# Ranks from one comparison per pair of keys with column counts on TensorE, and a causal convolution made of diagonal products on TensorE

**Profile.** How to read it: one execution, slowest core, us unless ns; L and a number is a source line. 1 busy time by engine, 2 the same in 40 slices (tenths; PEclk the granted TensorE clock), 3 DMA queues, 4 the chain that set the end, 5 groups by cost and what they waited for, 6 DMA issues and landing times. The chain is left out here.

```text
span 6175.9 us, 57108 instructions
## 1 busy us (share of the span) xinstructions
PE 3263.4 (53%) x16944; PEld 1939.1 (31%) x16944; DVE 3571.2 (58%) x7215; ACT 1003.4 (16%) x2962; POOL 3353.6 (54%) x3365
## 2 busy tenths in 40 slices
PE   3882223577777777777745555334333344343443
PEld 3761111333333333333324444222222222222222
DVE  2877997699999999999958888300000000000015
ACT  1000000233333333333312222000000000000002
POOL 1663444756656565655621110377777777777740
PEclk7665555788878888887768888766666666666676
DMA  4332323433333333333321111233333333333331
GB/s 134 90 106 88 82 79 92 116 89 96 95 90 96 88 96 90 95 93 88 96 63 35 38 35 34 65 103 103 103 103 102 103 104 104 103 103 103 103 98 67
DMA packets 296907, 551.11 MB, mean 89 GB/s; under 512 B 110761, under 2 KB 170263, under 8 KB 296140
## 3 DMA queue, kind: packets, MB, share of 16 engines
q0 software_dynamic: 163328, 427.37, 25.0%
q1 hardware_dynamic: 133288, 120.32, 7.2%
HBM read 508.33 MB, written 38.98 MB: 89 GB/s over the span
## 5 line engine op out<-in xcount | busy, mean ns | idle before, releaser
L636 POOL DMA_INDIRECT loc_rows<-proj_rows,loc_src x1568 | 1560.7, 995 | 1160.4 <-PE loc_psA L728 601.5
L1281 POOL DMA_INDIRECT gcn_rows<-x_scaled_rows,gcn_src x1568 | 1525.8, 973 | 606.4 <-issue 606.1
L1317 PE MATMUL gcn_psA<-gcn_rows,gcn_sel 128*48 128x256 f32 x3136 | 684.5, 616 | 1232.6 <-issue 1192.6
L1368 DVE TENSOR_TENSOR sums<-sums,gcn_psT 128x96 f32 x196 | 49.9, 255 | 1845.9 <-PE gcn_psT L1304 1845.9
L1317 PEld LDWEIGHTS gcn_psA<-gcn_rows,gcn_sel 128*48 128x48 f32 x3136 | 334.7, 196 | 1472.1 <-issue 1472.1
L728 PE MATMUL loc_psA<-loc_rows,loc_sel 128*48 128x261 f32 x3136 | 566.3, 523 | 359.7 <-DVE loc_rows L1062 356.9
L1130 DVE TENSOR_TENSOR_SCAN loc_h<-loc_decay,loc_state,loc_psB 128x250 f32<-128x250 f32 x800 | 542.3, 719 | 42.3 <-issue 37.0
L765 PE MATMUL loc_psY<-loc_hc,ident 128*128 128x500 f32 x800 | 506.5, 721 | 17.4 <-DVE loc_hc L1181 17.1
L728 PEld LDWEIGHTS loc_psA<-loc_rows,loc_sel 128*48 128x48 f32 x3136 | 248.0, 165 | 671.7 <-DVE loc_rows L1062 439.8
L1062 DVE TENSOR_TENSOR loc_rows<-loc_rows,loc_psw 128x2048 f32<-128x2048 f32 x196 | 446.8, 2280 | 9.5 <-ACT loc_rows L872 8.8
L1335 ACT COPY gcn_part<-gcn_psA 112x256 f32<-112x256 f32 x196 | 73.0, 372 | 1958.9 <-PE gcn_psA L1317 1958.9
(11 more groups left out here) (250 smaller groups left out, 5309.0 us busy)
## 6 DMA issues: line engine op xcount, KB each, us to landing
loc_dstrow<-dst_sel_d SPq DMA_DIRECT2D x392, 96.0 KB
loc_rows<-proj_rows,loc_src POOLq DMA_INDIRECT x1568
gcn_rows<-x_scaled_rows,gcn_src POOLq DMA_INDIRECT x1568
proj_rows<-tab_rows SPq DMA_DIRECT2D x10, 634.8 KB
loc_tscore<-target_scores SPq DMA_DIRECT2D x392, 2.2 KB
tab_xt<-xT_d SPq DMA_DIRECT2D x10, 625.0 KB
loc_xrows<-x_d SPq DMA_DIRECT2D x10, 625.0 KB
loc_xr<-ordered_rows SPq DMA_DIRECT2D x25, 250.0 KB
```

Source lines behind the costliest of these rows:

```text
L636: pool.indirect_dma_start(rows[:, s % SLOTS, k, 0:ROW], None, S.proj, bass.IndirectOffsetOnAxis(ap=src[:, s * KB + k:s * KB + k + 1], axis ...
L1281: pool.indirect_dma_start(rows[:, s % SLOTS, k, :], None, S.x1d, bass.IndirectOffsetOnAxis(ap=src[:, s * KB + k:s * KB + k + 1], axis=0)). ...
L1317: last = nc.tensor.matmul(lane, sel[:, s % 4, k], rows[:, s % SLOTS, k], start=(k < 2), stop=(k >= KB - 2))
```

**Old kernel.**

| what | value |
| --- | --- |
| median of the runs | 6170.77 us |
| profiled execution: its own time, its span | 6177.77 us, 6175.9 us |
| busy PE, DVE, ACT, POOL in the span | 53%, 58%, 16%, 54% |
| mean granted TensorE clock, in parts of full speed | 0.716 |
| first and last start of a rank's work on VectorE | 493.9 us, 1024.8 us |
| first and last start of a convolution operation | 1066.4 us, 2910.5 us |

**Reference program.**

```python
deg = jax.ops.segment_sum(jnp.ones((src.shape[0],), x.dtype), src, num_segments=n)
perm = jnp.argsort(deg + deg_noise, stable=True)
inv = jnp.argsort(perm)
y = _mamba(x[perm], ...)
...
# in _mamba, n = 6250, K = 4
xc, z = jnp.split(xs @ in_proj_w.T, 2, axis=-1)
xp = jnp.pad(xc, ((K - 1, 0), (0, 0)))
xc = sum((xp[k:k + n] * conv_w[:, k] for k in range(K))) + conv_b
xc = jax.nn.silu(xc)
```

**Patch.** Ranks: a tile's keys are compared (`is_lt`) only with the columns from its own tile on. The 0/1 results stay in `seen`, and TensorE multiplies each following block of 125 columns by a column of ones, adding the counts to column j of `psC`. A rank is the tile's own count, plus 125 times the tiles before it, minus its column count. Two buffers of `seen` alternate. The transfers of `tri` and `noise` move from the setup to the degrees step.

Convolution: eight diagonal 128x128 matrices (`taps`) are built once; TensorE makes four products for each half, and ScalarE reads tanh and the value from PSUM with the bias. The convolution moves from VectorE's unit 4 to TensorE's unit 4 and ScalarE's unit 5.

```diff
+            seen = H.sb("seen", [TP, 2, N], BF16)
+            ones = H.sb("ones", [TP, 1], BF16)
...
+                def rank(t):          # TensorE
+                    pe.wait_ge(strip_ready, t + 1)
+                    if t % RT == RT - 1:
+                        pe.wait_ge(rank_ready, t // RT + 1)
+                    for j in range(t + 1, TILES):
+                        last = nc.tensor.matmul(psC[0:TP, j:j + 1], seen[:, t % 2, j * TP:(j + 1) * TP], ones[:, :],
+                                                start=False, stop=True, skip_group_check=True)
+                    last.then_inc(strip_summed, 1)
...
+                    if n == 4 and on(PROJECT):          # TensorE
+                        pe.wait_ge(main_copied, a + 1)
+                        for half in range(2):
+                            for k in range(DCONV):
+                                last = nc.tensor.matmul(proj[:, half], taps[:, half, k], xin[:, half, k:k + CH], start=(k == 0), stop=(k == DCONV - 1))
+                        last.then_inc(conv_done, 1)
...
-                        if on(GATES) and n == 0:          # ScalarE
-                            act.wait_ge(conv_ready, b + 1)
-                            if b >= 1:
-                                act.wait_ge(xc_ready, b)
-                            link(act.activation(tanh[:, :, :], conv[:, :, :], ACT.Tanh))
-                            act.activation(tanh[:, :, :], tanh[:, :, :], ACT.Copy, bias=1.0).then_inc(tanh_ready, 1)
...
+                        if on(PROJECT) and n == 5:
+                            act.wait_ge(conv_done, a + 1)
+                            if a >= 1:
+                                act.wait_ge(xc_ready, a)
+                            for half in range(2):
+                                act.activation(tanh[:, half], proj[:, half], ACT.Tanh, bias=conv_b[:, half])
+                            for half in range(2):
+                                last = act.activation(conv[:, half], proj[:, half], ACT.Identity, bias=conv_b[:, half])
+                            last.then_inc(conv_left, 1)
+                            act.wait_ge(conv_left, a + 1)
+                            act.activation(tanh[:, :, :], tanh[:, :, :], ACT.Copy, bias=1.0).then_inc(tanh_ready, 1)
...
                         key = keycol[:, t:t + 1]          # VectorE
-                        for j, (a, b, op) in enumerate(pieces_of(t)):
-                            link(v.tensor_scalar(seen[:, 0:b - a], keys[:, a:b], key, 0.0, op, ALU.add, accum_out=smaller[:, t, j:j + 1]))
-                        link(v.scalar_tensor_tensor(seen[:, 0:TP], keys[:, t * TP:(t + 1) * TP], key, tri[:, :], ALU.is_equal, ALU.mult,
-                                                    accum_out=smaller[:, t, 7:8]))
+                        first = t * TP
+                        link(v.tensor_scalar(seen[:, t % 2, first:], keys[:, first:], key, 0.0, ALU.is_lt, ALU.add, accum_out=smaller[:, t, 0:1]))
+                        v.sem_inc(strip_ready, 1)
+                        link(v.scalar_tensor_tensor(seen[:, t % 2, first:first + TP], keys[:, first:first + TP], key, tri[:, :],
+                                                    ALU.is_equal, ALU.mult, accum_out=smaller[:, t, 1:2]))
...
+                            v.wait_ge(strip_summed, t)
+                            v.tensor_tensor(K.rank[:, group], total[:, :], psC[0:TP, group], ALU.subtract).then_inc(rank_ready, 1)
...
+                        for half in range(2):          # VectorE, once
+                            for k in range(DCONV):
+                                v.tensor_scalar(taps[:, half, k], K.ident[:, :], conv_w[:, half, k:k + 1], None, ALU.mult)
...
-                        if n == 4 and on(PROJECT):          # VectorE
-                            v.wait_ge(main_copied, a + 1)
-                            if on(GATES):
-                                v.wait_ge(xc_ready, b + 1)
-                            for half in range(2):
-                                last = v.tensor_scalar(conv[:, half], xin[:, half, 3:], conv_w[:, half, 3:4], conv_b[:, half], ALU.mult, ALU.add)
-                            link(last)
-                            for k in range(DCONV - 1):
-                                for half in range(2):
-                                    last = v.scalar_tensor_tensor(conv[:, half], xin[:, half, k:k + CH], conv_w[:, half, k:k + 1],
-                                                                  conv[:, half], ALU.mult, ALU.add)
...
```

More of the change, by code:

```diff
@@ L294, in local_block @@
     RT = 5
-    LONGEST = 1600
     LOG1P = [-0.0031760570127516985, 0.019542528316378593, -0.05637361481785774, 0.10543623566627502, -0.1526966691017151,
@@ L348, in order @@
                 at += 1
[L350 to L356, removed]
     with ExitStack() as stack:
@@ L379, in local_block @@
         emaxall = M.sb("emaxall", [TP, EP])
[L380 to L386, removed]
         with ExitStack() as early:
@@ L408, in local_block @@
             keys = H.sb("keys", [TP, N])
-            seen = H.sb("seen", [TP, LONGEST], BF16)
+            seen = H.sb("seen", [TP, 2, N], BF16)
+            ones = H.sb("ones", [TP, 1], BF16)
+            degrow = H.sb("degrow", [TILES, TP])
+            noise = H.sb("noise", [TILES, TP])
+            keyrow = H.sb("keyrow", [TILES, TP])
+            keycol = H.sb("keycol", [TP, TILES])
+            tri = H.sb("tri", [TP, TP])
+            total = H.sb("total", [TP, RT])
+            before = H.sb("before", [TP, TILES])
+            smaller = H.sb("smaller", [TP, TILES, 2])
             xrows = H.sb("xrows", [TP, 2, RT, D])
@@ L426, in local_block @@
         conv = M.sb("conv", [128, 2, CH])
+        taps = M.sb("taps", [128, 2, DCONV, 128])
         tanh = M.sb("tanh", [128, 2, CH])
@@ L471, in local_block @@
             "key_parts_in", "key_ready", "key_out", "keys_in", "col_done", "col_copied")
-        rank_ready, scattered = sems("rank_ready", "scattered")
+        strip_ready, strip_summed, rank_ready, scattered = sems("strip_ready", "strip_summed", "rank_ready", "scattered")
         xrows_in = [M.sem(f"xrows_in{i}") for i in range(2)]
@@ L475, in local_block @@
         x_in, x_turned, xT_ready, main_done, main_copied = sems("x_in", "x_turned", "xT_ready", "main_done", "main_copied")
-        z_done, z_left, z_copied, zs_ready, conv_ready, tanh_ready, xc_ready = sems(
-            "z_done", "z_left", "z_copied", "zs_ready", "conv_ready", "tanh_ready", "xc_ready")
+        z_done, z_left, z_copied, zs_ready, conv_done, conv_left, tanh_ready, xc_ready = sems(
+            "z_done", "z_left", "z_copied", "zs_ready", "conv_done", "conv_left", "tanh_ready", "xc_ready")
         dbc_done, part1_ready, rest1_ready, part2_ready, rest2_ready, parts_ready = sems(
@@ L511, in _ @@
                 sp.dma_start(rel[:, :].bitcast(I32), A.dst_cols).then_inc(setup_in, 16)
-                sp.dma_start(tri[:, :], A.tri).then_inc(setup_in, 16)
-                sp.dma_start(noise[:, :], A.node_vec.rearrange("(t p) -> t p", p=TP)).then_inc(setup_in, 16)
                 sp.wait_ge(setup_done, 1)
@@ L559, in degrees @@
                     sp.dma_start(S.deg.rearrange("(h l) -> h l", l=LO), hist[:, :]).then_inc(hist_out, 16)
+                    sp.dma_start(tri[:, :], A.tri).then_inc(key_parts_in, 16)
+                    sp.dma_start(noise[:, :], A.node_vec.rearrange("(t p) -> t p", p=TP)).then_inc(key_parts_in, 16)
                     sp.wait_ge(hist_out, 16)
@@ L628, in _ @@
             def _(pool):
-                pool.wait_ge(setup_in, 64)
+                pool.wait_ge(setup_in, 32)
                 def gather(s):
@@ L780, in unit @@
                             pe.wait_ge(params_in, 16 * 12)
-                            pe.wait_ge(init_ready, 1)
+                            pe.wait_ge(init_ready, 2)
                         pe.wait_ge(x_in, (a + 1) * 16)
@@ L786, in unit @@
                         elif i == 1:
-                            pe.wait_ge(main_copied, 1)
+                            pe.wait_ge(conv_left, 1)
                         for j in range(CT):
@@ L800, in unit @@
                             last.then_inc(main_done, 1)
+                    if n == 4 and on(PROJECT):
[4 more added lines that the diff above has]
+                        last.then_inc(conv_done, 1)
                     if n == 6 and on(GATES):
                         if on(PROJECT):
-                            pe.wait_ge(main_copied, a + 1)
+                            pe.wait_ge(conv_left, a + 1)
                         else:
@@ L855, in body @@
                             key_columns()
+                        elif what == "rank" and j < TILES - 1:
+                            rank(j)
                         elif what == "unit":
@@ L919, in unit @@
                             if a >= 1:
-                                act.wait_ge(conv_ready, a)
+                                act.wait_ge(conv_done, a)
```

(47 more changed lines are left out.)

**Forecast.** The prediction took VectorE to bound the kernel in both changed places. From 6170.8 us it took 150 for the ranks and 40 for the convolution and added 2 for the taps: about 5983 us, range 5925 to 6035.

**Effect.** Faster: a run takes 3.1% less time than it did.

The kernel after takes 5981.25 us (median of 4 runs, 5976.63 to 5986.27) against 6175.3 us of before in the same comparison: a ratio of 0.969, 95% interval 0.9678 to 0.9702, 194 us less. The profiled executions split the difference into stages. The middle columns of the table are two experiments, each with one half of the change alone.

The account below looks back on a forecast made before the run.

Parts of the forecast that it names:

- VectorE bounds both places: Rank stage and scan: VectorE sets the pace, 95% busy while ranks are made; shorter strips take 200 us off its work.
- TensorE's 1,225 one-column products: Rank stage: the column counts moved to TensorE fit into its idle time.
- Not all of the 200 us shortens the stage: Rank stage: GpSimd sets the pace from the middle on, so the stage takes about 380 us, 150 us saved.
- The forecast's rule: Rank stage: GpSimd issues eight gathers and two scatters per superblock, 13 us, which sets the pace from the middle on.
- the ranks' term of 150 us: Rank stage: its whole saving, 531 us down to about 380, counts as 150 us off the kernel time.
- The convolution's eight operations cost 88 us on the path: Convolution on VectorE: eight operations take 3.5 us per chunk, 88 us for 25 chunks, all on the path.
- Building the taps: Convolution: making the diagonal matrices adds 2 us.
- A TensorE block of up to 7.5 us, and 2 us of new waits per chunk: Convolution: sixteen matmul records ahead of the next spread, partly hidden by VectorE's other work, leave 40 us saved.
- The strongest way to a slower kernel: Both places: late sums cut the ranks to 100 us, unhidden blocks lose 175 us, ending at 6245 us; slower, chance 0.03.

**Why the prediction came out at the right time, with both of its terms off.**

The forecast was 5983 us: 150 us saved by the ranks, 40 by the convolution, 2 lost to building the diagonal matrices (taps). The kernel took 5981.25 us, 194 us less than before (ratio 0.969, 0.9678 to 0.9702). The main cause is the halved comparison. With the new ranks alone the kernel saved 119 us (6055.67 against 6174.39 us), with the new convolution alone 72 us (6102.31 us). So the ranks gave 31 us less than forecast and the convolution, with its taps, 34 us more. The two errors cancelled: that the sum came within 2 us is luck.

**VectorE bounds both places, and the shorter strips (a tile's keys compared only with the columns from its own tile on) take 200 us off it.** This held: VectorE's work in the rank stage fell from 500.0 to 299.6 us. TensorE's 1,225 one-column products stayed off the path, as forecast: no wait for them is among VectorE's waits of the stage.

**Not all of the 200 us shortens the stage, as GpSimd sets the pace from the middle on.** The size was nearly right, the reason only in part: the stage went from 530.9 to 389.3 us, 142 us against the 150 forecast. The forecast's rule was GpSimd's issue of eight gathers and two scatters, 13 us a superblock. Its own figures give about 366 us for the stage (12.5 superblocks falling from 19.5 to 13 us, 12.5 at 13) and not the 380 that it wrote. Two runs separate what sets the pace. With the strips cut to 125 columns the stage still took 309 us, with GpSimd occupied 298 of them: that floor is real. But the stage of after lies 80 us above it. There VectorE waits 59.6 us for target rows, because SyncE issues their load behind a wait for the scatters and behind a load of 625 KB. With that load moved three ranks down the queue the stage took 351 us and the kernel 5947.17 us, another 34 us less, and GpSimd was occupied 171 of 176 us in the second half of the stage, against 160 of 194 in after. So the forecast's rule holds once this wait is gone. The forecast did not name the wait; its 380 us came near the 389 measured by another route.

**What the stage gains reaches the end: the ranks' term of 150 us failed here.** 19 us are given back behind the ranks. Before, GpSimd had idled 16.3 us for the last ranks, and it issued their first scatter at 1025.6 us, at once. Now it is still busy with gathers when the last rank is made near 890 us and issues that scatter at 908.5 us, and VectorE waits 27.5 us instead of 9.4 for the last one before it can prepare the scan. That leaves 123 of the 142 us; the timed 119 us differ from it by no more than executions differ.

**The convolution's eight operations cost 88 us on the path.** This nearly held: in the stretch from the first to the last stored result the operations of before take 70.0 us, for 21 chunks, which is 83 us for 25; without them VectorE is busy 63 us less there, and the stretch is 72 us shorter. Building the taps takes 1.7 us of VectorE, beside the 2 us forecast.

**A TensorE block of up to 7.5 us, and 2 us of new waits per chunk: this step failed, by the size of the block.** It was priced from four records of the same size that took 1.87 us at the low level of the clock. The block takes 3.54 us, 0.88 us for four, because it runs at the high level: its 400 records took 371 to 478 ns, median 374, where those of the projection in before had a median of 622, and the granted clock was 1.00 in the block looked at, which starts at 2044.47 us. TensorE had worked without a pause there since 2039.82 us, at first at a granted clock of 0.55 (a superblock's sums, then products of the scan). The Trainium skill, "TensorE: Matmul & The Clock Gate", section "What's actually happening", gives the array two clocks, 1.2 and 2.4 GHz; the trace agrees, with 1.88 and 1.01 us for four such records of a projection at granted clocks of 0.54 and 1.00. A block of 3.5 us stays behind VectorE's other work: VectorE's idle time in the scan went from 123 to 114 us, and its wait for the spread (the product behind the block that VectorE needs next) from 45.6 to 38.7 us. The rest of the step was sound. With every product issued twice the block took 6.92 us and the kernel 59 us longer, 2.4 us per chunk, so 2 us would have been about right for the block that the forecast had in mind.

**The strongest way to a slower kernel** had late sums on TensorE cut the ranks' gain to 100 us and unhidden blocks turn the convolution into a loss. The ranks' gain of 119 us did lie nearer to 100 than to 150, but by the loads and the scatters named above: with the load of x moved, GpSimd waits for TensorE's sums only 4.8 us in the second half of the stage. The blocks stayed hidden. ScalarE waits 47.0 us in the scan for them, but VectorE's idle time there did not grow.

Left open: how the 59.6 us of waits divide between the wait in SyncE's queue and the 625 KB ahead of the target rows. The trace speaks for the load, by the times from issue to landing in the last section, but no run has the one without the other. Open too is why the first rank starts 5 to 6 us later with the new convolution (499.1 us alone, 500.0 with the ranks, 493.9 before), though none of its work has run by then, and how the 4 us or so that the ranks alone lost after the scan came about (3042.9 to 3046.6 us); both are within the differences between executions.

**What to carry to other kernels.**

Price a block on TensorE at both levels of the clock, and look up which level its neighbours have: the same four records cost 0.9 to 1.9 us here, the block came out hidden at 3.54 us, and a block of 6.92 us cost 2.4 us a chunk. When work is taken off the engine that sets a stage's pace, follow the queues that used to run ahead of it: here 34 us lay in a small load that stood behind a wait and a large load in one queue, and 18 us in scatters that used to be early. A sum that comes out right is no proof of its terms; two runs with one half of the change each showed errors of over 30 us that cancelled.

**What the runs showed of the hardware.**

More work on TensorE made its other work faster. The mean granted clock in the scan was 0.81 before, 0.84 with the convolution on TensorE and 0.86 with every product of it issued twice; a record of the state's sum (128x500, f32), a product that all three kernels have, took 728, 699 and 688 ns on average from 1300 to 2700 us of the executions. With the new ranks alone it stayed at 0.81 and 722 ns, and with the new convolution alone it was 0.84 and 704 ns, so the gain comes with the convolution. In this kernel a part of what the moved work costs TensorE came back that way.

The one-column products cost far more than their column: 17 of them, each with its own 125x125 bf16 weights, took 1.97 us in the rank stage, 116 ns each, at a granted clock of 0.50. A bf16 product of 500 columns took 0.37 us at a granted clock of 1.00. The weight loads fill nearly all of it: over all 1,225 they are busy 123.7 us and the products 127.6. TensorE's busy time in that stage rose from 136 to 253 us.

A small load came late behind a large one in the same queue: behind 625 KB the target rows (two loads of 96 KB) took 10.7 to 13.8 us from issue until VectorE could use them. With no such load ahead, the rows issued at 701.69 us had moved 3.3 us later.
